# Value matmuls with their 17 columns repeated seven times, and a router matmul with both halves of its weights side by side

### What does this kernel compute?

```python
def _L1_xattn_ref(q, k, v, w_q, w_k, w_v, w_out, mask):
    ...
    scores = jnp.einsum('bghnd,bgsd->bghns', query, key) / D_HEAD ** 0.5
    scores = jnp.where(mask, scores, jnp.finfo(scores.dtype).min)
    attention = jax.nn.softmax(scores, axis=-1)
    out = jnp.einsum('bghns,bgsd->bghnd', attention, value)
    out = out.transpose(0, 3, 1, 2, 4).reshape(b, n, D_MODEL)
    return out @ w_out.T

def _L1_ffn_ref(x, A, B, Wr):
    ...
    scores = xf @ Wr.T
    top_vals, top_idx = jax.lax.top_k(scores, TOPK)
    gates = jax.nn.softmax(top_vals, axis=-1)
    G = jnp.zeros((N, K), xf.dtype).at[jnp.arange(N)[:, None], top_idx].set(gates)
    h = jnp.einsum('nd,krd->nkr', xf, A)
    out = jnp.einsum('nkr,kdr->nd', h * G[:, :, None], B)
    return (out * SCALING).reshape(*prefix, -1)

x = x + jnp.tanh(g_xattn[1]) * _L1_xattn_ref(_layernorm(x), ctx, ctx, ...)
x = x + jnp.tanh(g_ffn[1]) * _L1_ffn_ref(_layernorm(x), A, B, Wr)
```

### What was edited?

`attend` moves `vx` through a broadcast view, seven copies side by side, 119 columns in place of 17. Copies land to the right of a head's 17 columns, where the next head's matmul starts anew or nobody reads. The router multiplies the high part of its rows with high and low weights as one operand of 128 columns, and then adds low rows by high weights to the first 64: four matmuls of 128 columns and four of 64, where there were twelve of 64. The two halves of the scores are added after that, by a ScalarE copy of the second half (`router_part`) and a VectorE addition.

```diff
@@ -31,6 +31,7 @@
 HPG = HEADS // GROUPS
 PAIRS_G = GROUPS // 2
 VW = DH + 1
+COPIES = 7
 SLOTS = (0, 1, 0), (0, 0, 1)
 TOP_ROW = 3 * 32
 STACK = TOP_ROW + 4
@@ -178,6 +179,7 @@
         re, rk, G = (ctx_s[:, :, k * EXPERTS:(k + 1) * EXPERTS] for k in (2, 3, 4))
         rt = ctx_s[:, :, 5 * EXPERTS:5 * EXPERTS + 16].rearrange("p u (k e) -> p u k e", k=2)
         rs = ctx_s[:, :, 5 * EXPERTS + 16:5 * EXPERTS + 20]
+        rp = ctx_s[:, :, 5 * EXPERTS + 32:7 * EXPERTS + 32].rearrange("p u (k e) -> p u k e", k=2)
 
 
         q_turn = nc.dram_tensor("q_turn", (P, 2, 2, HPG * S), F32, kind="Internal").ap()
@@ -229,8 +231,8 @@
         inv_den, att_set, aT_mm, aT_high, aT_low, o_mm = (
             sem(n) for n in ("inv_den", "att_set", "aT_mm", "aT_high", "aT_low", "o_mm"))
 
-        r_mm, h_mm, r_top, r_less, r_top2, r_less2, r_neg, r_exp, r_kept, r_sum, r_inv, gate_set = (
-            sem(n) for n in ("r_mm", "h_mm", "r_top", "r_less", "r_top2", "r_less2", "r_neg", "r_exp",
+        r_mm, r_part, r_score, h_mm, r_top, r_less, r_top2, r_less2, r_neg, r_exp, r_kept, r_sum, r_inv, gate_set = (
+            sem(n) for n in ("r_mm", "r_part", "r_score", "h_mm", "r_top", "r_less", "r_top2", "r_less2", "r_neg", "r_exp",
                              "r_kept", "r_sum", "r_inv", "gate_set"))
         hg_set, hT_mm, hT_high, hT_low, e_mm, stored = (
             sem(n) for n in ("hg_set", "hT_mm", "hT_high", "hT_low", "e_mm", "stored"))
@@ -632,10 +634,14 @@
                 act.wait_ge(xT_mm[3], b + 1)
                 copy(xT[:, u, 0, :, :], bank[:, 4 * u, :]).then_inc(xT_high[3], 1)
 
+            def router_part(b, u):
+                act.wait_ge(r_mm, b + 1)
+                copy(rp[:, u, 0, :], bank[:, 4 * u + 1, EXPERTS:2 * EXPERTS]).then_inc(r_part, 1)
+
             def router_exp(b, u):
                 act.wait_ge(r_neg, b + 1)
                 act.wait_ge(r_less, b + 1)
-                a.activation(re[:, u, :], bank[:, 4 * u + 1, 0:EXPERTS], ACT.Exp, bias=rs[:, u, 0:1]).then_inc(r_exp, 1)
+                a.activation(re[:, u, :], rp[:, u, 1, :], ACT.Exp, bias=rs[:, u, 0:1]).then_inc(r_exp, 1)
 
             def minus_maxima(i, u):
                 act.wait_ge(mT_mm, 2 * i + u + 1)
@@ -662,6 +668,7 @@
                 if ahead:
                     minus_maxima(i + 1, 0)
                 else:
+                    router_part(0, 0)
                     router_exp(0, 0)
                     experts_high(1, 1)
 
@@ -680,9 +687,11 @@
                 for u in (0, 1):
                     b = 2 * i + u
                     turned_gated_high(b, u)
+                    router_part(b + 1, 1 - u)
                     router_exp(b + 1, 1 - u)
                     experts_high(b + 2, u)
             turned_gated_high(B - 2, 0)
+            router_part(B - 1, 1)
             router_exp(B - 1, 1)
             turned_gated_high(B - 1, 1)
 
@@ -903,8 +912,10 @@
                 low(xT[:, u, 1, :, :], bank[:, 4 * u, :], xT[:, u, 0, :, :]).then_inc(xT_low[3], 1)
 
             def choose_experts(b, u):
-                s = bank[:, 4 * u + 1, 0:EXPERTS]
-                dve.wait_ge(r_mm, b + 1)
+                s = rp[:, u, 1, :]
+                dve.wait_ge(r_part, b + 1)
+                v.tensor_tensor(s, bank[:, 4 * u + 1, 0:EXPERTS], rp[:, u, 0, :], ALU.add).then_inc(r_score, 1)
+                dve.wait_ge(r_score, b + 1)
                 settle()
                 v.max(rt[:, u, 0, :], s).then_inc(r_top, 1)
                 dve.wait_ge(r_top, b + 1)
@@ -1287,7 +1298,8 @@
                 pe.wait_ge(probs, STEPS * i + s + 1)
                 for j in range(HPG):
                     at = (g % 4 * HPG + j) * VW
-                    last = mm(bank[:, AV_BANK[g // 4], at:at + VW], ET[:, s % 4, j, :], vx[:, u, g, :])
+                    last = mm(bank[:, AV_BANK[g // 4], at:at + COPIES * VW], ET[:, s % 4, j, :],
+                              vx[:, u, g, :].unsqueeze(1).broadcast_to([P, COPIES, VW]))
                 last.then_inc(av_mm, 1)
 
             def turned_attention(i, u):
@@ -1313,8 +1325,9 @@
             def router_mm(b, u):
                 pe.wait_ge(xT_low[3], b + 1)
                 for c in range(C):
-                    last = mm3(bank[:, 4 * u + 1, 0:EXPERTS], [xT[:, u, w, c, :] for w in (0, 1)],
-                               [WR[:, w, c, :] for w in (0, 1)], c == 0, c == C - 1)
+                    mm(bank[:, 4 * u + 1, 0:2 * EXPERTS], xT[:, u, 0, c, :], WR[:, :, c, :], c == 0, False)
+                for c in range(C):
+                    last = mm(bank[:, 4 * u + 1, 0:EXPERTS], xT[:, u, 1, c, :], WR[:, 0, c, :], False, c == C - 1)
                 last.then_inc(r_mm, 1)
 
             def experts_in(b, u, i):
```

### What did one profiled run look like?

The page is one execution under the profiler, slowest core; times in us unless marked ns, Lnnn a source line. Parts: engine busy times, 40 slices in busy tenths (PEclk is TensorE's granted clock), DMA queues, the critical chain, the costliest instruction groups (busy, mean ns, idle before and its releaser), DMA issues.

```text
span 500.3 us, 6928 instructions
## 1 busy us (share of the span) xinstructions
PE 450.4 (90%) x2384; PEld 357.6 (71%) x2384; DVE 265.5 (53%) x810; ACT 133.6 (27%) x266; POOL 119.3 (24%) x133
## 2 busy tenths in 40 slices
PE   5679999869997599988899889998999999999996
PEld 1445455436895389977799769986988888888885
DVE  2669999996854621235613562338113544444542
ACT  3434366321440032220432024311411111110110
POOL 2644563472933355560000000000000000000000
PEclk9979999989998955997999899989956999999999
DMA  5893322000029522473105610380000000000001
GB/s 186 256 361 94 87 82 68 0 0 1 1 117 192 148 86 85 137 200 65 47 0 179 135 45 3 130 185 4 3 1 0 1 21 22 13 8 21 22 21 42
DMA packets 18966, 38.37 MB, mean 77 GB/s; under 512 B 3305, under 2 KB 7145, under 8 KB 17537
## 3 DMA queue, kind: packets, MB, share of 16 engines
q1 hardware_dynamic: 17584, 31.09, 22.0%
q0 software_dynamic: 1072, 6.95, 4.3%
q10 hardware_dynamic: 288, 0.07, 0.1%
HBM read 25.29 MB, written 8.39 MB: 67 GB/s over the span
## 4 chain that ended last, share of the span: by engine, by line
PE 58%; DVE 21%; DMA 10%; issue 5%; SPq 2%; ACT 2%; POOL 1%; DVEq 0%; POOLq 0%
PE bank L1054 53%; DMA kst<-k_turn 5%; PE bank L1064 4%; DVE mx L961 3%; DMA k_turn<-kp 2%; DVE less L758 2%; DMA X<-in_x 2%; DVE delay_terms L788 2%; DVE less L743 1%; DVE wts L771 1%; DVE expc L763 1%; DVE delay_terms L780 1%; DVE top L750 1%; DVE xn L714 1%; DVE top L739 1%
## 5 line engine op out<-in xcount | busy, mean ns | idle before, releaser
L1054 PEld LDWEIGHTS bank<-vx,ET 128*128 128x128 f32 x512 | 74.2, 212 | 5.0
L1054 PE MATMUL bank<-never,ident_bf 128*128 128x512 bf16 x128 | 56.3, 440 | 14.9 <-DMA kst<-k_turn 7.1
L1054 PE MATMUL bank<-vx,ET 128*128 128x17 f32 x512 | 68.0, 269 | 0.0
L399 POOL TENSOR_TENSOR var_eps<-mv,eps 128x1 f32 x8 | 1.5, 188 | 236.7 <-DVE mv L706 236.7
L649 ACT ACTIVATE ET<-bank 128x512 f32<-128x512 f32 x64 | 38.1, 597 | 74.4 <-PE bank L1054 74.4
L961 DVE TENSOR_REDUCE mx<-bank 128x4 f32<-128x512 f32 x64 | 40.8, 686 | 13.4 <-PE bank L1054 12.9
L1054 PE MATMUL bank<-MB,qst 128*128 128x512 f32 x192 | 45.7, 393 | 1.0 <-DVE qst L710 1.0
L1054 PE MATMUL bank<-MA,xT 128*128 128x512 f32 x192 | 46.0, 395 | 0.0
L1054 PE MATMUL bank<-qst,kst 100*128 100x512 f32 x64 | 41.7, 654 | 0.0
L1054 PEld LDWEIGHTS bank<-MB,qst 128*128 128x128 f32 x192 | 35.5, 188 | 8.4 <-DVE qst L710 1.2
L1054 PEld LDWEIGHTS bank<-MA,xT 128*128 128x128 f32 x192 | 35.9, 190 | 7.3
(11 more groups left out here) (137 smaller groups left out, 711.4 us busy)
## 6 DMA issues: line engine op xcount, KB each, us to landing
qst<-q_turn SPq DMA_DIRECT2D x24, 256.0 KB, 5.4
ctx_s<-in_ctx SPq DMA_DIRECT2D x16, 256.0 KB, 3.1
q_turn<-qp SPq DMA_DIRECT2D x4, 1024.0 KB, 3.9
kst<-k_turn SPq DMA_DIRECT2D x24, 128.0 KB, 5.7
X<-in_x SPq DMA_DIRECT2D x8, 256.0 KB, 5.0
spectra<-spectra SPq DMA_DIRECT2D x16, 128.0 KB, 2.4
k_turn<-kp SPq DMA_DIRECT2D x4, 512.0 KB, 2.9
raw<-in_moe_a POOLq DMA_DIRECT2D x2, 1024.0 KB, 5.7
```

What stands on the lines that cost most here:

```text
L1054: return t.matmul(o, l, r, start=start, stop=stop)
```

### What were the times without the change?

| | |
|---|---|
| median of the runs | 502.08 us |
| profiled execution | 502.12 us, span 500.3 us |
| mean granted TensorE clock | 0.918 |
| TensorE matmul busy | 450.4 us, 90% of the span |
| VectorE, ScalarE, GpSimd busy | 53%, 27%, 24% |
| value matmuls, 128x17 f32 | 512 passes, 68.0 us, mean 269 ns, shortest 180 ns |
| a plain f32 matmul of 512 columns (`delay_terms`, `M`) | 64 passes, mean 594 ns |
| exponential of a step on ScalarE | 64, mean 597 ns |
| router matmuls, 128x64, from 388 to 495 us | 84, mean 277 ns |

### What happened to the run time?

The edit saved 3.8% of the run time.

The kernel with the change takes 479.5 us, the median of four runs (477.3 to 481.51), beside 500.27 us (495.29 to 509.03) for the kernel before; the ratio is 0.9616, with a 95% interval of 0.9508 to 0.9723. The ratio leaves out the slowest run of the kernel before (509.03 us), so it is nearer to 1 than the quotient of the medians, 479.5 / 500.27 = 0.958.

What follows compares the result with a forecast made beforehand. The prediction took TensorE to set the pace in attention and to be busy throughout the experts' stage. Its terms summed as 502.1 + 1 (copies) - 9 (last pair) - 5 (first pair) - 3.6 (router) = 485 us, range 476 to 499.

Steps and rivals of the forecast that it cites:

- The last pair gives 9 us back: Last pair's value steps, clock 0.60 from 360 to 390 us: wider passes hold the clock, returning some 9 of 12 us.
- The first pair gives 5 us back: First pair, clock 0.50 from 175 to 200 us after a DMA wait: early recovery returns 5 of its 12 us.
- The copies cost 1 us: Value passes in attention: 119 columns stream in about 99 ns, under the 101 ns a pass takes; 1 us counted.
- the 44 us: Strongest way to slower: streaming adds to weight loads, 86 ns for 512 passes, ending near 528 us; slower by over 2% 0.07.
- The router gives 3.6 us: Router in the experts' stage: 8 matmuls for 12, at 112 ns each, save 3.6 us over eight batches.
- The new copy and addition cost nothing: Router's new copy on ScalarE and addition on VectorE: well ahead of the gates' use, so no cost.

### Why was the prediction right?

The forecast was 485 us, from 476 to 499, and faster by over 2% at 0.72; 479.5 us were measured. The main cause of the measured gain is the clock: with the wider value passes TensorE kept 2.4 GHz through most of the first and the last pair of batches, where it had run at 1.2 for long stretches (granted clock 0.50 from 175 to 200 us and 0.60 from 360 to 390, then 1.00 in both). The two pairs took 37.1 and 53.3 us in place of 46.5 and 64.2, 20.3 us of the 24.5 us between the two profiled spans. With the copies alone they gave 18.8 us and the kernel took 484.42 us, with the router alone 503.54 us, and the kernel before, run beside these two, 497.99 us.

- **The last pair gives 9 us back.** Right: it gave 10.9, 9.8 of them from its first value passes on (44.6 us before, 34.8 after, some 0.4 by a router call) and 1.1 ahead of these. Its value steps, with no other matmuls between, had pulled the clock down at about 360 us while TensorE was busy for all of the ten microseconds before (granted clock 1.00 from 350 to 360). With the copies in that pair alone, it stayed at 1.00 from 360 to 390 and the pair took 35.2 us from its first value passes on, 56.2 in all. With 17 columns and twelve other matmuls of 512 columns put into its steps, the steps stayed at full clock too and it took 58.8 us.
- **The first pair gives 5 us back.** Right in kind, too small: 9.4 us. Its clock falls in a wait of TensorE for a DMA (4.53 us before, 3.56 after), which the change leaves. The prediction took the recovery to come halfway; after the change the clock is at 1.00 from 175 us on, some 4 us after that wait, where it had stayed at 0.50 until 200. With the copies in the last pair alone the first pair still took 46.5 us. The Trainium skill, in "TensorE: Matmul & The Clock Gate", section "HAM oscillation — how this bites in real kernels", lays a fall of the clock to TensorE's waits for DMA between bursts. The trace agrees for the first pair; for the fall at about 360 us in the last pair it doesn't, since no wait stood ahead of it.
- **The copies cost 1 us.** Right that the streaming hides, but the term was mis-sized: about 2.4 us, an estimate of 30 times 0.08. The prediction took eight passes in 0.81 us for 101 ns a pass and let 99 ns of streaming hide under that. The passes are 112 ns apart with 17 columns and with 119 alike (24 passes took 2.60 us and then 2.68). What grew is the first pass of a group, from some 30 to 106 ns before the second, so a step's eight passes take 0.89 us in place of 0.81. Of the 56 groups of passes, 30 show this in the profile of the kernel after; where a projection follows at once, or a wait ends later anyway, it costs next to nothing. The gains of the pairs above have their part of it in them already. It is far from the 44 us that the passes would have cost had the streaming come on top. In the same page, section "LDWEIGHTS (loading the stationary operand)", the Trainium skill puts a load at its columns over 1.2, in ns: by this, 128 columns take an estimated 107 ns. The trace agrees within some 5 ns at full clock: 112 ns from pass to pass.
- **The router gives 3.6 us.** Right: a call takes 0.90 us in place of 1.34, 112 ns a matmul at 64 or 128 columns alike, and the experts' stage, with seven of the eight calls, 104.0 us in place of 107.1. By itself it can't be seen in the total, since the kernel with the router alone kept the half clock, and its scatter.
- **The new copy and addition cost nothing.** Right: from one router call to the next TensorE takes 13.2 us in place of 13.6, all that the call itself saves. In three batches VectorE's second gating multiplication still waits for TensorE, but 0.34 to 0.58 us where it was 1.2 to 1.6: more than half of the slack is spent.
- **Not foreseen:** the quicker first pair runs into its next input. The wait for the second pair's keys grew from 2.41 to 4.95 us (4.69 with the copies alone, whose first pair is quicker too). A mean granted clock of 0.98 in place of 0.95 gave part of this back, and the two middle pairs took 1.9 us more; the kernel with the router alone took 1.8 us more there without any of this, so that figure is within the scatter. Another 3.0 us of the 24.5 lie ahead of the first step, in code that the change leaves alone, and are of the size of that stretch's scatter.

### What carries over to other kernels?

Where a matmul's pace doesn't hang on the columns it moves (here 112 ns from pass to pass with 17 columns or with 119), more columns are nearly free: 0.08 us for a group of passes, and nothing where other work hides it. They can be worth far more than they cost if the granted clock shows half speed in that stretch: here the copies cost some 2.4 us and the two pairs gave 18.8 us net by the copies alone. Look at the clock by stretch before counting instructions: a TensorE that is busy all the time can still be at half clock. When a time is divided by a count, check it with a longer group: eight passes in 0.81 us looked like 101 ns each and were 112 after a quick first. A saving of 3 us in another stage can only be measured in the total once the clock is steady.

### What did the runs show of the hardware?

- The granted clock fell from 2.4 to 1.2 GHz in the middle of back-to-back work: in the kernel before, eight value passes grew from 0.96 to 1.72 us within two steps, with no idle time between. What TensorE had done before was 17-column value passes and two 512-column matmuls a step; the same steps with 119 columns, or with one 512-column matmul more, kept the clock. No run shows why the first kind of step lost it and the others didn't.
- The clock also carries the scatter of the kernel's time. The seven further runs of the kernel before fall into the order of their mean granted clock, from 490.6 us at 0.936 to 510.8 us at 0.895; the four runs with the change lie within 4.2 us, at 0.964 to 0.977.
- A value pass with its own 128x128 f32 weights starts 112 ns after the one before at a granted clock of 1.00, whether it moves 17 columns or 119. At 0.50, with 17 columns, eight passes take 1.56 us in place of 0.81.
